# Mixture-of-experts attention: the next batch's expert products placed between the steps of a batch's attention

## The diff under test

TensorE's program of a batch becomes one fixed order. The 24 products of the next batch stand between the attention's steps, all of q first, then k, then v (before: q, k and v of one token tile after the other). They take two PSUM banks in turn where they took six. The tokens and routing logits of the batch after the next stand ahead of the output product; VectorE computes that routing, and adds the first two output tiles to the residual within it. The batch norm's moments and result of batch b are computed during batch b + 1. All eight copies of the transposed mix are ScalarE's, where VectorE had half. Scores and exponentials keep two banks, the transposed probabilities one. The first batch's products and the second batch's tokens stand ahead of the loop. The routing weights are copied once per batch to a second buffer. The helpers pe_attention, act_attention, dve_attention and pool_attention are gone and their steps are written out in the stage.

```diff
--- before.py
+++ after.py
@@ -1915,20 +1794,55 @@
 moe_ready, moe_copied = sem("moe_ready"), sem("moe_copied")
 reduced = [sem("reduced_pool"), sem("reduced_dve")]
 zt_ready, mixed_done = sem("zt_ready"), sem("mixed_done")
-mix_ready = [sem("mix_ready_act"), sem("mix_ready_dve")]
-mix_copied = [sem("mix_copied_act"), sem("mix_copied_dve")]
-L.extra_tokens_reader, L.extra_tokens_per = lengths_done, QT
-STEPS, NM, RING = 28, 24, 6
-def wait_reduced(eng, b, n):
-    eng.wait_ge(reduced[0], at(b, 2 * QT, n - n // 3))
-    eng.wait_ge(reduced[1], at(b, QT, n // 3))
+weights_kept = sem("weights_kept")
+S, TB, Z, ring, J = [banks[0][:], banks[1][:]], banks[2][:], banks[3][:], [banks[4][:], banks[5][:]], [banks[6][:], banks[7][:]]
+weights_mix = take(QT, E)
+qT, kT, zT, probs, probsT, mixT = L.qT, L.kT, L.zT, L.probs, L.probsT, L.mixT
+tokens_ready, tokens_copied = sem("tokens_ready"), [sem("tokens_copied_act"), sem("tokens_copied_dve")]
+logits_ready, raw_copied = sem("logits_ready"), sem("raw_copied")
+k_ready, q_ready, k_copied, q_copied = sem("k_ready"), sem("q_ready"), sem("k_copied"), sem("q_copied")
+mix_ready, mix_copied = sem("mix_ready"), sem("mix_copied")
+STEPS, NM, NQK, RING = 28, 24, 2 * QT, 2
+moe = lambda m: (m // 8, m // 2 % QT, m % 2)
...
+        def tokens_item(b, mixes):
+            wait_positive(pe, mix_copied, mixes)
+            pe.wait_ge(L.tokens_loaded, 16 * (b + 1))
+            wait_positive(pe, raw_copied, b)
+            for k in range(KT):
+                apart(pe, L.passed["pe"])
+                for t in range(QT):
+                    last = nc.tensor.transpose(J[k][:, t * P:(t + 1) * P], L.tokens[:, t, k * P:(k + 1) * P], L.ident)
+                last.then_inc(tokens_ready, 1)
+            for e in range(2):
+                pe.wait_ge(tokens_copied[e], b + 1)
+            apart(pe, L.passed["pe"])
             for t in range(QT):
                 for k in range(KT):
-                    last = nc.tensor.matmul(L.J[0][:, E * t:E * t + E], L.xT[:, k, t * P:(t + 1) * P], sim_unit[:, k, :], start=(k == 0), stop=(k == KT - 1))
-            last.then_inc(L.item_ready[0], 1)
-            pe.wait_ge(xh_ready, 2 * (b + 1))
-            pe.wait_ge(xl_ready, 2 * (b + 1))
...
+        def moe_product(b, m):
+            if m == 0:
+                pe.wait_ge(xh_ready, 2 * (b + 1))
+                pe.wait_ge(xl_ready, 2 * (b + 1))
+            kind, t, half = moe(m)
+            wait_positive(pe, moe_copied, b * NM + m - RING + 1)
+            rows, cols = slice(t * P, (t + 1) * P), slice(512 * half, 512 * half + 512)
+            parts = [(xa[:, k, rows], wa[:, kind * KT + k, cols]) for k in range(KT) for xa, wa in ((xh, wh), (xh, wl), (xl, wh))]
+            apart(pe, L.passed["pe"])
+            for n, (xa, wa) in enumerate(parts):
+                last = nc.tensor.matmul(ring[m % RING], xa, wa, start=(n == 0), stop=(n == len(parts) - 1))
+            last.then_inc(moe_ready, 1)
+        def transpose_kq(b):
+            pe.wait_ge(reduced[0], NQK * (b + 1))
...
+        def batch(b, products=True, more=True):
+            def product(*ms):
+                for m in ms if products else ():
+                    moe_product(b + 1, m)
+            transpose_kq(b)
+            product(0, 1, 2)
+            scores(b, 0)
+            scores(b, 1)
+            product(3)
+            scores(b, 2)
+            product(4)
+            scores(b, 3)
+            for u in range(QT):
+                product(5 + u)
+                transposes(b, u)
+            product(9, 10)
+            values(b)
+            product(11)
+            transpose_z(b)
+            product(*range(12, 19))
+            for c in range(0, 8, 2):
+                transpose_mix(b, c)
+                transpose_mix(b, c + 1)
+                product(19 + c // 2)
+            product(23)
+            if more:
+                tokens_item(b + 2, 8 * (b + 1))
+            output(b, b + 3 if more else NB)
+        tokens_item(0, 0)
+        for m in range(NM):
+            moe_product(0, m)
+        tokens_item(1, 0)
+        batch(0)
+        with nc.Fori(1, NB - 2, engines=[ET.PE]) as b:
+            batch(b)
+        batch(NB - 2, more=False)
+        batch(NB - 1, products=False, more=False)
...
+        def batch(b, more=True):
+            act.wait_ge(q_ready, b + 1)
+            scale_copy(nc, 0, qT[0:d], J[0][0:d], d ** -0.5).then_inc(q_copied, 1)
+            for u in range(QT):
+                nk = (u + 1) * P
+                act.wait_ge(L.negmax_ready, b * QT + u + 1)
+                nc.scalar.activation(probs[:, u, 0:nk], S[u % 2][:, 0:nk], ACT.Exp,
+                                     bias=L.negmax[:, u:u + 1], accum_out=L.sums[:, u:u + 1]).then_inc(L.exp_done, 1)
+            for u in range(QT):
+                act.wait_ge(L.probsT_ready, b * QT + u + 1)
+                nc.scalar.activation(probsT[:, 0, 0:u + 1, u * P:(u + 1) * P],
+                                     TB[:, 0:(u + 1) * P].rearrange("p (k q) -> p k q", k=u + 1), ACT.Copy).then_inc(L.probsT_copied, 1)
+            if more:
+                lengths(b + 2)
+            for c in range(8):
+                act.wait_ge(mix_ready, 8 * b + c + 1)
+                scale_copy(nc, 0, mixT[:, c, :], J[c % 2], 1.0).then_inc(mix_copied, 1)
+            if more:
+                take_tokens(b + 2)
...
+        def route(b, adds_of=None):
             steps = [0]
...
             step(nc.vector.tensor_copy(index_f, index))
@@ -2100,46 +2120,107 @@
             step(nc.vector.tensor_tensor(fallback, fallback, fallback2, ALU.add))
...
             step(nc.vector.tensor_tensor(weights_, masked, inverse.unsqueeze(2).broadcast_to([P, QT, E]), ALU.mult))
             assert steps[0] == STEPS, steps[0]
-            for m in range(NM):
-                t, kind, half = m // 6, m // 2 % 3, m % 2
...
+        def keep_weights(b):
+            nc.vector.tensor_copy(weights_mix, weights_).then_inc(weights_kept, 1)
+            dve.wait_ge(weights_kept, b + 1)
+            apart(dve, L.passed["dve"])
+        def weighted(b, m):
+            kind, t, half = moe(m)
+            n = kind * QT + t
+            if n < 3:
+                wait_positive(dve, reduced[1], QT * b)
+            elif n - 3 < NQK:
+                dve.wait_ge(reduced[0], b * NQK + n - 2)
+            else:
+                dve.wait_ge(reduced[1], b * QT + n - 2 - NQK)
+            dve.wait_ge(moe_ready, b * NM + m + 1)
+            nc.vector.tensor_tensor(product[n % 3][:, 8 * half:8 * half + 8, :], ring[m % RING].rearrange("p (e d) -> p e d", e=8),
+                                    weights_[:, t, 8 * half:8 * half + 8].unsqueeze(2).broadcast_to([P, 8, d]), ALU.mult).then_inc(moe_copied, 1)
+            if kind == 2 and half == 1:
+                dve.wait_ge(moe_copied, b * NM + m + 1)
+                nc.vector.tensor_reduce(qkv[:, kind * QT + t, :], product[n % 3].rearrange("p e d -> p d e"), AX, ALU.add).then_inc(reduced[1], 1)
...
+        def batch(b, first=False, products=True, more=True):
+            def copies(*ms):
+                for m in ms if products else ():
+                    weighted(b + 1, m)
+            dve.wait_ge(k_ready, b + 1)
+            scale_copy(nc, 1, kT[0:d], J[1][0:d], 1.0).then_inc(k_copied, 1)
+            copies(0, 1, 2)
+            lower_max(b, 0)
+            lower_max(b, 1)
+            copies(3)
+            inverse_sum(b, 0)
+            lower_max(b, 2)
+            copies(4)
+            inverse_sum(b, 1)
+            lower_max(b, 3)
+            copies(5)
+            inverse_sum(b, 2)
+            copies(6)
+            inverse_sum(b, 3)
+            copies(7)
+            if not first:
+                dve_moments(nc, dve, L, b - 1)
+            copies(8, 9, 10)
+            dve.wait_ge(L.values_done, b + 1)
+            nc.vector.tensor_copy(zT[0:d, 0, :], Z[0:d]).then_inc(L.z_copied, 1)
+            copies(11)
             for t in range(QT):
-                nc.vector.tensor_tensor(mixed[:, t, :].rearrange("p (e d) -> p e d", e=E),
-                                        L.Z[:, d * t:d * t + d].unsqueeze(1).broadcast_to([P, E, d]),
-                                        weights_[:, t, :].unsqueeze(2).broadcast_to([P, E, d]), ALU.mult).then_inc(mixed_done, 1)
+                mix(b, t)
+                copies(12 + 2 * t, 13 + 2 * t)
+            if not first:
+                dve_result(nc, dve, L, b - 1)
+            copies(20, 21, 22, 23)
+            if products:
+                keep_weights(b + 1)
+            if more:
+                take_tokens(b + 2)
+                route(b + 2, b)
+            for t in range(2 if more else 0, QT):
+                add(b, t)
         for i in range(3 * KT):
             dve.wait_ge(weights_high, i + 1)
             nc.vector.tensor_tensor(wl[:, i, :], whole[:, i, :], wh[:, i, :].bitcast(F32), ALU.subtract).then_inc(weights_low, 1)
-        project(0)
...
+        def batch(b, first=False, products=True, more=True):
```

(173 more changed lines are left out.)

111 lines of the change are left out of this document (39 added, 72 removed).

## What the kernel has to compute

```python
x = layernorm(x + _L0_ffn_ref(x, sim_matrix, gates, q_proj, k_proj, v_proj, o_proj))

def _L0_ffn_ref(hidden_states, ...):                      # 16 experts, head of 64
    logits = normalize(x) @ normalize(sim_matrix) - sigmoid(gates)
    ...                                                   # relu, at least 2 experts active
    rw = softmax(masked_logits)                           # b t 16
    q = einsum('bte,bted->btd', rw, einsum('btc,ecd->bted', x, q_proj))
    k = einsum('bte,bted->btd', rw, einsum('btc,ecd->bted', x, k_proj))
    v = einsum('bte,bted->btd', rw, einsum('btc,ecd->bted', x, v_proj))
    scores = where(causal, einsum('bqd,bkd->bqk', q, k) / 8, -inf)
    attn = einsum('bqk,bkd->bqd', softmax(scores), v)
    mixed = attn[:, :, None, :] * rw[..., None]
    return einsum('bted,edc->btc', mixed, o_proj)
```

## The kernel as it stood

| what | value |
|---|---|
| median of three runs | 4443.41 us |
| the profiled execution | 4447.59 us, span 4445.8 us |
| TensorE matmuls busy | 3907.2 us, 88% |
| VectorE busy | 2373.1 us, 53% |
| ScalarE busy | 1801.8 us, 41% |
| GpSimd busy | 1236.1 us, 28% |
| first to last expert product | 1545.4 to 2167.4 us of the span |

### Profiler output for the unedited kernel

The page is one execution under the profiler, slowest core; times in us unless marked ns, Lnnn a source line. Parts: engine busy times, 40 slices in busy tenths (PEclk is TensorE's granted clock), DMA queues, the critical chain, the costliest instruction groups (busy, mean ns, idle before and its releaser), DMA issues. The chain is left out here.

```text
span 4445.8 us, 78369 instructions
## 1 busy us (share of the span) xinstructions
PE 3907.2 (88%) x23116; PEld 2469.8 (56%) x23116; DVE 2373.1 (53%) x6338; ACT 1801.8 (41%) x4417; POOL 1236.1 (28%) x2227
## 2 busy tenths in 40 slices
PE   7999999979999787888779999985999997899998
PEld 4666666645555465666545555543333333678777
DVE  4555555545656565554546565653666663443342
ACT  4555555544545311111136566661555553211111
POOL 2333333333434242332236565651000000000000
PEclk9999999989999898888889899986999998899999
DMA  1000000020100100000010100014434431000000
GB/s 66 16 16 16 19 15 13 11 73 19 35 22 23 43 1 28 14 14 26 12 41 26 30 30 26 25 35 150 123 91 109 122 87 31 32 15 14 28 14 15
DMA packets 132853, 169.92 MB, mean 38 GB/s; under 512 B 20852, under 2 KB 95348, under 8 KB 131700
## 3 DMA queue, kind: packets, MB, share of 16 engines
q1 hardware_dynamic: 132600, 166.92, 12.9%
HBM read 114.91 MB, written 51.38 MB: 37 GB/s over the span
## 5 line engine op out<-in xcount | busy, mean ns | idle before, releaser
L903 DVE TENSOR_REDUCE arena<-bank 128x1 f32<-128x512 f32 (+3 forms) x768 | 414.3, 546 | 321.7 <-PE bank L683 226.7
L227 POOL TENSOR_TENSOR small<-small,consts 128x4 f32<-128x4 f32 x48 | 48.9, 1018 | 1452.9 <-DVE small L207 1441.4
L1538 DVE TENSOR_REDUCE arena<-bank 128x1 f32<-128x512 f32 x512 | 339.5, 687 | 209.5 <-PE bank L1311 204.5
L982 POOL TENSOR_SCALAR arena<-arena 128x512 f32<-128x512 f32 (+3 forms) x512 | 280.2, 548 | 525.6 <-DVE arena L907 518.8
L1465 ACT ACTIVATE arena<-bank 128x512 f32<-128x512 f32 x512 | 296.0, 597 | 288.0 <-PE bank L1322 273.9
L751 PE MATMUL bank<-arena_parts 128*128 128x512 f32 (+1 forms) x1344 | 387.0, 425 | 14.5 <-DVE arena_parts L876 8.4
L828 ACT ACTIVATE arena<-bank 128x512 f32<-128x512 f32 (+3 forms) x384 | 188.9, 492 | 499.9 <-PE bank L699 498.7
L1728 PE MATMUL bank<-experts_parts 128*128 128x512 f32 x1440 | 355.7, 398 | 15.0 <-DVE experts_parts L1850 14.4
L679 PE MATMUL bank<-arena 64*128 64x512 f32 (+3 forms) x1536 | 357.2, 537 | 12.2 <-ACT weights_even L836 12.2
L156 ACT ACTIVATE arena<-bank 128x512 f32<-128x512 f32 (+1 forms) x200 | 119.7, 598 | 560.7 <-PE bank L1991 250.7
L1728 PEld LDWEIGHTS bank<-experts_parts 128*128 128x128 f32 x1440 | 274.4, 191 | 77.8 <-issue 14.5
(11 more groups left out here) (274 smaller groups left out, 7510.1 us busy)
## 6 DMA issues: line engine op xcount, KB each, us to landing
tokens_after<-result SPq DMA_DIRECT2D x40, 512.0 KB, 3.1
tokens<-tokens_after SPq DMA_DIRECT2D x40, 512.0 KB, 4.1
residual<-tokens_after SPq DMA_DIRECT2D x40, 512.0 KB, 3.9
l1x_q_rows<-arena_parts SPq DMA_DIRECT2D x24, 512.0 KB, 4.0
l1x_k_rows<-arena_parts SPq DMA_DIRECT2D x24, 512.0 KB, 3.8
arena_parts<-l1x_q_rows SPq DMA_DIRECT2D x64, 192.0 KB, 4.5
arena_parts<-l1x_k_rows SPq DMA_DIRECT2D x64, 192.0 KB, 5.0
weights_more<-l1a_inverse_rows SPq DMA_DIRECT2D x128, 64.0 KB, 2.0
```

The source lines that it names most:

```text
L903: nc.vector.tensor_reduce(negmax[:, u:u + 1], S[u % 4][:, 0:nk], AX, ALU.max, negate=True).then_inc(L.negmax_ready, 1)
L982: nc.gpsimd.tensor_scalar(pr, pr, rinv[:, u:u + 1], 1.0, ALU.mult, ALU.mult).then_inc(L.probs_ready, 1)
L1538: nc.vector.tensor_reduce(negmax[g % 2][:, qt, column:column + 1], S[turn_of(n)], AX, ALU.max, negate=True).then_inc(max_done, 1)
```

## Timing with the edit

The edit saved 1.4% of the run time.

The changed kernel took 4382.12 us (median of 4 runs, 4366.32 to 4406.19) and the kernel before 4442.69 us (median of 4, 4438.15 to 4453.91): a ratio of 0.9857 with a 95% interval of 0.9821 to 0.9893, and 60.6 us by the medians. (The two medians alone would give 0.9864.) The kernel is faster by 1.4%, a small gain but clear of the scatter, and near the forecast of 4393 us.

The account below looks back on a forecast made before the run. TensorE was taken to set the pace, with work for 73.45 of a batch's 89.5 us. A gain of 11 us over seven batches (77 us), against 27 us once at the start, gave 50 us: 4393 us, between 4362 and 4428.

Parts of the forecast that it names:

- the idle time won: TensorE's waits in a batch, filled by products: 6 us of 16 us idle time would go.
- the speed won: Attention's gaps filled, so the granted clock rises from 0.75 there: about 5 us more a batch.
- What stays idle: TensorE idle time remaining in each batch of the changed kernel, estimated at 10 us.
- the tokens' copy: Copy of the tokens waits behind the last weighting and a v sum: about 3.5 us a batch in all.
- v sums and mixing: With two banks, these and weighting hold VectorE longer than the products take: about 3 us a batch.
- The short waits between score, softmax and transposes: The rest of the 10 us a batch that TensorE stays idle, forecast only as short waits.
- The start: First batch's routing and products, and second batch's routing ahead of the first k copy: 27 us lost once.
- The causes that I had named: First routing less hidden by two banks, its v sums holding products, second routing ahead of first k copy: 27 us.
- the gain per batch: Idle time gone plus faster clock: 11 us a batch, 77 us over seven batches with products beside them.
- The way to a slower kernel: Two banks tie TensorE to VectorE's order, each product waiting 1 us: 24 us a batch, about 4480 us; slower, chance 0.05.

Follow-up runs that it names:

- in the second: The changed kernel unaltered, on another chip, against the kernel before there: 4380.11 us (median of 4), ratio 0.9857.

## Looking back

### Why the prediction was right in its direction and its sum, and where its terms were off

The forecast was 4393 us (4362 to 4428) and the time is 4382.12.

**The main cause.** The change is faster because TensorE, which sets the pace of this layer, computes expert products of the next batch while the attention's short dependent steps wait for VectorE, ScalarE and GpSimd. With the attention's twelve products put back into one block behind it, and the rest of the change kept, the kernel took 4432.35 us, 17.7 less than the kernel before on the same chip, where the whole change had brought 60.6. A batch then took 81.9 us against 73.7 with the change and 87.5 before, and 58.0 of the 78.7 us that the layer had become shorter were gone. The rest of the gain belongs to the other parts of the change, which were not all undone one by one.

**It has two halves.** I had put the idle time won at 6 us a batch and the speed won, by a clock that stays up, at 5 us. The traces show 8.0 (15.9 to 7.9 idle) and 5.9 (71.7 to 65.8 busy, for the same matmuls). That the clock is a cause and not a companion was shown by adding 22 matmuls a batch, which nothing reads, to two waits of the kernel before: the granted clock went from 0.87 to 0.94, a batch from 87.4 to 82.7 us, and the whole to a ratio of 0.9950 (0.9919 to 0.9982). The Trainium skill, TensorE: Matmul & The Clock Gate, section What's actually happening, states that the throttled state is the default and activity releases it; these runs agree. The same page of the Trainium skill, section A second HAM failure mode: psum-queue depth-cycling, tells of a kernel that lost clock by short idles while it cycled through PSUM banks. If the same held here, the products on two banks, with gaps of up to 1.2 us, would have lost clock too. In this kernel the stretch of attention and products, 26.1 us long, was granted 1.00, and the measurement decides.

**What stays idle.** I forecast 10 us a batch with 3.5 us for the tokens' copy and 3 us for v sums and mixing. The two waits measured 2.90 and 2.57 us, the whole 7.9. The short waits between score, softmax and transposes, which I had left at more than 3 us, came to little over 2.

**The place of tokens and routing.** I had counted only through the waits what it brings to draw the tokens, logits and routing of the batch after the next ahead of the output. With them put back behind the output, a batch took 4.8 us more in the trace (78.5 against 73.7), since the routing on VectorE then holds up the copy of k, and the third product waits 5.86 us. In whole times this part is not resolved: the kernel took 4392.31 us with it undone, a ratio of 0.9862 to the kernel before, against 0.9857 with it.

**The start.** I forecast 27 us lost once, against a gain of 11 us in each of seven batches, the first included. Measured, the stretch up to the first k and q transposes became 13.5 us longer, and the first batch lost 1.1 us where the next five gained 13.8 each. Set against that gain the start cost 13.5 + 1.1 + 13.8 = 28.4 us, so this term was right in size. The causes that I had named are in the trace: the products stop for 6.05 us on the two banks until the first routing is done, and the third product of the second batch waits 5.65 us behind the second routing. Part of the 13.5 us is not lost but moved: the second batch's tokens and logits stand there now.

**The term that was mis-sized** is thus the gain per batch, 11 us where batches 1 to 5 gained 13.8, which makes 20 us over seven batches. Two gains I had put at nothing: batch 6, which has no tokens beside its output any more, gained 7.1 us beyond that, and the last batch, which has no products beside it in either kernel, gained 3.3. With these the layer's sum is 79 us and not 50. The trace has 78.7.

**Where luck helped.** The measured medians differ by 60.6 us in the first comparison and by 79.2 us (4459.31 to 4380.11) in the second. The layer took 615.4 us in both traces of the changed kernel, while the part behind it, which no edit touches, varied from 2193 to 2242 us between traces of related kernels with the granted clock. Both traces of the changed kernel are of its fastest execution, and the spans of the first pair of traces differ by 81.3 us. I take the difference between 78.7 and 60.6 to lie in that scatter. No trace of a median execution was seen, so this is argued and not shown. If it is so, the closeness of 4393 to 4382.12 is in part luck: the forecast gave the layer a third too little.

**The way to a slower kernel**, each product waiting 1 us on its two banks, did not happen: in batches 1 to 5 the trace has no wait of a product, and where VectorE was behind, it was the transposes of the mix that waited, 2.6 us a batch. Its price was also off: 24 us in each of seven batches, with the forecast's own gain of 77 us and start of 27 us, gives about 4560 us and not 4480.

### What to carry to other kernels

Where a chain of short dependent steps shares its main engine with a long block of independent work, cut the block and put one piece behind each step, in the same order on every engine that handles it; two PSUM banks were enough here, where one piece's matmuls (1.4 us) outlast its eviction (0.69 us). Count the gain twice: the idle time that goes, and the clock that stays up for the matmuls around it, and price the second by rows at both levels. When whole times scatter by 1%, compare the layer's own length in the traces, which repeated to 0.1 us here.

### What the hardware showed that I had not expected

- Matmuls that nothing reads made the kernel before faster by 0.5% and, in the changed kernel, a batch 1.8 us shorter. In this layer the waits of 2.6 to 4.3 us on TensorE cost more than their length.
- The output behind the routing logits began at a granted clock of 0.5 to 0.6 for 4 to 6 us, even where most of the wait ahead of the logits was filled. TensorE had been busy with sixteen matmuls of 16 columns. The same output without logits ahead of it ran at 1.00 throughout in 13.98 us; but in one batch of the kernel before, behind short waits and without logits, it too began at 0.50. The cause is open.
- Layers that no edit touched took 2193 to 2242 us from one trace to another, at granted clocks of 0.92 to 0.89, with the busy times of VectorE, ScalarE and GpSimd the same within 2.2 us.
